# Second expert stage: the down product in fp32r, with doubled weight columns stationary and its moving values split in two

**Trace summary.** How to read it: one execution, slowest core, us unless ns; L and a number is a source line. 1 busy time by engine, 2 the same in 40 slices (tenths; PEclk the granted TensorE clock), 3 DMA queues, 4 the chain that set the end, 5 groups by cost and what they waited for, 6 DMA issues and landing times. The chain is left out here.

```text
span 1421.7 us, 32120 instructions
## 1 busy us (share of the span) xinstructions
PE 1038.4 (73%) x8682; PEld 928.4 (65%) x8683; DVE 777.6 (55%) x2925; ACT 612.1 (43%) x1351; POOL 745.3 (52%) x992
## 2 busy tenths in 40 slices
PE   1788788888833899983055555535999999999991
PEld 1667666666622777863044444424999999999991
DVE  1367677667761444442378888862444444444443
ACT  0566666666621232231075665622333333333330
POOL 1337777677763777774027777762333333333331
PEclk9888889899965555565555555556999999999995
DMA  5001010000115444443402122115444444444425
GB/s 168 2 1 31 28 31 28 28 31 29 34 38 143 128 126 129 126 129 97 162 22 70 54 57 68 56 40 192 154 159 166 157 152 156 167 158 151 155 101 183
DMA packets 85151, 138.89 MB, mean 98 GB/s; under 512 B 22950, under 2 KB 58918, under 8 KB 84582
## 3 DMA queue, kind: packets, MB, share of 16 engines
q1 hardware_dynamic: 65432, 109.41, 23.7%
q0 software_dynamic: 17920, 27.04, 5.8%
q10 hardware_dynamic: 1728, 1.60, 0.4%
HBM read 41.58 MB, written 35.49 MB: 54 GB/s over the span
## 5 line engine op out<-in xcount | busy, mean ns | idle before, releaser
L1207 POOL DMA_INDIRECT m_done<-m_y_sb,m_x_in x304 | 291.2, 958 | 358.3 <-DVE m_y_sb L1278 282.8
L1272 DVE TENSOR_TENSOR m_ht<-m_h_ps,m_silu 114x512 f32<-114x512 f32 (+1 forms) x296 | 183.3, 619 | 280.6 <-PE m_h_ps L1232 146.2
L1245 PE MATMUL m_y_ps<-m_w_down,m_ht 114*128 (+1 forms) x2048 | 297.5, 289 | 15.1 <-DVE m_ht L1272 9.6
L1265 ACT ACTIVATE m_silu<-m_h_ps 114x512 f32<-114x512 f32 (+1 forms) x296 | 160.0, 540 | 344.9 <-PE m_h_ps L1232 344.9
L1245 PEld LDWEIGHTS m_y_ps<-m_w_down,m_ht 114*128 114x128 f32 (+1 forms) x2048 | 278.8, 208 | 41.5 <-issue 41.2
L1232 PE MATMUL m_h_ps<-m_x_lo,m_w_now 128*114 128x256 f32 (+1 forms) x1024 | 304.3, 326 | 0.0
L1009 POOL DMA_INDIRECT m_sent<-m_rows,m_slot x256 | 253.4, 990 | 93.2 <-issue 77.2
L1232 PE MATMUL m_h_ps<-m_x_hi,m_w_now 128*114 128x256 f32 (+1 forms) x1024 | 277.6, 300 | 0.0
L1232 PEld LDWEIGHTS m_h_ps<-m_x_hi,m_w_now 128*114 128x114 f32 (+1 forms) x1024 | 204.0, 199 | 0.0
L1232 PEld LDWEIGHTS m_h_ps<-m_x_lo,m_w_now 128*114 128x114 f32 (+1 forms) x1024 | 204.0, 199 | 0.0
L249 POOL TENSOR_TENSOR t_sb<-t_sb,row_max 128x512 f32<-128x512 f32 x64 | 66.8, 1043 | 89.6 <-DVE row_max L384 89.6
(11 more groups left out here) (193 smaller groups left out, 1823.8 us busy)
## 6 DMA issues: line engine op xcount, KB each, us to landing
m_w_now<-m_w_up_both SPq DMA_DIRECT2D x72, 684.0 KB, 3.6
m_x_in<-m_sent SPq DMA_DIRECT2D x152, 130.0 KB, 2.6
m_w_now<-m_w_up_both SPq DMA_DIRECT2D x80, 128.0 KB
m_back<-m_done SPq DMA_DIRECT2D x32, 256.0 KB, 5.6
m_w_up_raw<-in_m_w_up SPq DMA_DIRECT2D x16, 342.0 KB, 3.2
m_done<-m_y_sb,m_x_in POOLq DMA_INDIRECT x304, 2.6
m_sent<-m_rows,m_slot POOLq DMA_INDIRECT x256, 2.4
m_sent<-m_fill_rows SPq DMA_DIRECT2D x1, 2080.0 KB, 6.3
```

The source lines that it names most:

```text
L1207: nc.gpsimd.indirect_dma_start(out=moe.done, out_offset=bass.IndirectOffsetOnAxis(ap=x_in[i][:, s, 2 * C:2 * C + 1].bitcast(U32), axis=0), ...
L1245: last = nc.tensor.matmul(y_ps[i % 2][:, s * C:(s + 1) * C], ht[k][:, c * ROWS + s * P:c * ROWS + (s + 1) * P], moe.w_down[:, bass.ds(e * ...
L1265: nc.scalar.activation(silu[b][:], h1_ps[b][0:hidden, 0:WIDE], ACT.Silu).then_inc(silu_done.sem, 1)
L1272: nc.vector.tensor_tensor(ht[k][:], h2_ps[b][0:hidden, 0:WIDE], silu[b][:], ALU.mult).then_inc(h_kept.sem, 1)
```

**Starting point.**

| what | value |
|---|---|
| time, median of 3 (lowest to highest) | 1419.55 us (1417.96 to 1420.39) |
| the profiled execution, its span | 1423.48 us, 1421.7 us |
| mean granted TensorE clock over the span | 0.765 |
| busy over the span: TensorE, VectorE, ScalarE, GpSimd | 1038.4, 777.6, 612.1, 745.3 us |
| fp32 matmuls of all down products (L1245) | 2048, 297.5 us busy |
| silu in the second expert stage, 114x512 (L1265, 1050 to 1350 us) | 158, mean 598 ns |
| `t_sb` subtraction on GpSimd, 128x512 (L249) | 64, mean 1043 ns |
| weight load of a tile in the second expert stage | 684.0 KB |

**Task.**

```python
def _L1_ffn_ref(x, router_w, w1, w2, w3):
    B, T, C = x.shape                      # C = 64, 8192 tokens
    flat = x.reshape(-1, C)
    probs = jax.nn.softmax(flat @ router_w.T, axis=-1)
    topk_probs, topk_idx = jax.lax.top_k(probs, TOP_K)          # TOP_K = 2 of 8
    topk_probs = topk_probs / (jnp.sum(topk_probs, axis=-1, keepdims=True) + 1e-09)
    ...
    h1 = jnp.einsum('nc,ehc->neh', flat, w1)
    h3 = jnp.einsum('nc,ehc->neh', flat, w3)
    h = jax.nn.silu(h1) * h3
    y = jnp.einsum('neh,ech->nec', h, w2)                       # the down product
    out = jnp.einsum('ne,nec->nc', gates, y)
    return out.reshape(B, T, C)
```

**Change tried.** The weights of the down product of the second expert stage are kept as 128 columns a chunk: 64 rounded to fp32r and 64 with the rest. They are made in the mixing stage, one piece a unit, by ScalarE and GpSimd. In the expert stage they are loaded for each tile beside the up weights. The hidden values go first to an fp32 tile, are rounded by ScalarE (`h_hi`) and subtracted by VectorE (`h_lo`), and are now the moving operand, 256 columns at a time. The product comes out transposed, its two halves in rows 0 to 63 and 64 to 127; ScalarE copies it to SBUF, and two fp32 matmuls against two stacked identities (`halves`) turn it back and add the halves. The first expert stage has one chunk and keeps its path.

```diff
@@ -742,6 +742,31 @@
                                      ).then_inc(self.lo_done.sem, 1)
 
 
+class Doubled:
+
+
+    def __init__(self, ctx, nc, sems, name, rows, blocks):
+        self.nc, self.rows, self.blocks = nc, rows, blocks
+        self.both = ctx.enter_context(nc.sbuf_tensor(name + "_both", [rows, blocks * 2 * C], F32R))
+        self.hi_done = Signal(sems, nc, name + "_hi_done", 1)
+        self.lo_done = Signal(sems, nc, name + "_lo_done", 1)
+
+    def piece(self, raw, n):
+        k = self.blocks // UNITS
+        return (columns(raw, n, k * C).rearrange("p (k c) -> p k c", c=C),
+                columns(self.both, n, k * 2 * C).rearrange("p (k a c) -> p k a c", a=2, c=C))
+
+    def act_hi(self, act, raw, n):
+        src, both = self.piece(raw, n)
+        self.nc.scalar.activation(both[:, :, 0], src, ACT.Copy).then_inc(self.hi_done.sem, 1)
+
+    def pool_lo(self, pool, raw, n):
+        src, both = self.piece(raw, n)
+        pool.wait_ge(self.hi_done.sem, self.hi_done.count(n))
+        self.nc.gpsimd.tensor_tensor(both[:, :, 1], src, both[:, :, 0].bitcast(F32), ALU.subtract
+                                     ).then_inc(self.lo_done.sem, 1)
+
+
 class Moe:
 
 
@@ -765,7 +790,12 @@
         self.sent = nc.dram_tensor(prefix + "sent", ((experts * self.REGION + experts) * ROWS, 2 * C + 2), F32).ap()
         self.done = nc.dram_tensor(prefix + "done", (self.FILL + 2 * experts * ROWS, C), F32).ap()
         self.router = Split(ctx, nc, sems, prefix + "router", experts)
-        self.w_down = sb("w_down", [hidden, experts * chunks * C])
+        self.split = chunks > 1
+        if self.split:
+            self.w_down = None
+            self.down = Doubled(ctx, nc, sems, prefix + "w_down", hidden, experts * chunks)
+        else:
+            self.w_down = sb("w_down", [hidden, experts * chunks * C])
         self.router_bias = sb("router_bias", [P, experts])
         self.number = sb("number", [P, experts])
         self.region_row = sb("region_row", [P, experts])
@@ -777,18 +807,19 @@
         self.filled = Signal(sems, nc, prefix + "filled", 16 * experts)
         self.emptied = Signal(sems, nc, prefix + "emptied", 16)
         self.listed = Signal(sems, nc, prefix + "listed", 1)
-        self.loads = [(self.w_down, "w_down"), (self.router_bias, "router_bias"), (self.number, "number")]
+        self.loads = [(self.router_bias, "router_bias"), (self.number, "number")]
         self.w_up = Stacked(ctx, nc, sems, prefix + "w_up", experts * 2 * self.HALF, UNITS)
 
     def load(self, sp, ins):
         self.router.load(sp, ins)
+        sp.dma_start(self.w_down[:], ins[self.prefix + "w_down"]).then_inc(self.loaded, 16)
         for tile, name in self.loads:
             sp.dma_start(tile[:], ins[self.prefix + name]).then_inc(self.loaded, 16)
         sp.dma_start(self.fill[:, :, 2 * C:], ins[self.prefix + "fill"].rearrange(
             "(p e) c -> p e c", p=P)[:, :, C:]).then_inc(self.loaded, 16)
 
     def wait_loaded(self, eng):
-        eng.wait_ge(self.loaded, 16 * (len(self.loads) + 1))
+        eng.wait_ge(self.loaded, 16 * (len(self.loads) + 2))
 
     def empty_tiles(self):
 
@@ -1145,7 +1176,6 @@
     GROUPS = -(-chunks // 2)
     SIDE = chunks // GROUPS
     WIDE = SIDE * ROWS
-    BEHIND = 1 if GROUPS == 1 else 2
     with ExitStack() as ctx:
         def sb(name, shape, dt=F32):
             return ctx.enter_context(nc.sbuf_tensor(prefix + name, shape, dt))
@@ -1161,20 +1191,31 @@
         w_now = [sb(f"w_now{i}", [P, 2 * HALF], F32R) for i in range(KEPT)]
         x_hi, x_lo = ([sb(f"x_{x}{i}", [P, ROWS], F32R) for i in range(4)] for x in ("hi", "lo"))
         silu = [sb(f"silu{i}", [hidden, WIDE]) for i in range(2)]
-        ht = [sb(f"ht{i}", [hidden, WIDE]) for i in range(4)]
+        if moe.split:
+            h = [sb(f"h{i}", [hidden, WIDE]) for i in range(2)]
+            h_hi, h_lo = ([sb(f"h_{x}{i}", [hidden, WIDE], F32R) for i in range(4)] for x in ("hi", "lo"))
+            down_now = [sb(f"down_now{i}", [hidden, chunks * 2 * C], F32R) for i in range(KEPT)]
+            yt = [sb(f"yt{i}", [P, ROWS]) for i in range(2)]
+            halves = sb("halves", [P, C])
+        else:
+            ht = [sb(f"ht{i}", [hidden, WIDE]) for i in range(4)]
         xt_ps = [ps("x_t_ps0"), ps("x_t_ps1")]
         h1_ps, h2_ps = [ps("h1_ps0"), ps("h1_ps1")], [ps("h2_ps0"), ps("h2_ps1")]
         y_ps = [ps("y_ps0"), ps("y_ps1")]
+        yt_ps = y_ps[1]
 
         spare = sig("x_spare", 0)
         x_loaded = [sig(f"x_loaded{i}", 16) for i in range(PASS)]
-        w_loaded = [sig(f"w_loaded{i}", 16) for i in range(KEPT)]
+        w_loaded = [sig(f"w_loaded{i}", 32 if moe.split else 16) for i in range(KEPT)]
         xt_done = sig("x_t_done")
         hi_kept, lo_kept = sig("hi_kept"), sig("lo_kept")
         h1_done, h2_done = sig("h1_done", GROUPS), sig("h2_done", GROUPS)
         silu_done = sig("silu_done", GROUPS)
         h_kept = sig("h_kept", GROUPS)
         down_done = sig("down_done", GROUPS)
+        halves_done = sig("halves_done")
+        h_hi_kept, h_lo_kept = sig("h_hi_kept", GROUPS), sig("h_lo_kept", GROUPS)
+        yt_kept, turned = sig("yt_kept"), sig("y_turned")
         y_kept = sig("y_kept")
         y_sent = moe.y_sent
 
@@ -1195,10 +1236,17 @@
 
             if not isinstance(n, int) or n >= KEPT:
                 sp.wait_ge(h2_done.sem, h2_done.count(n - KEPT))
+                if moe.split:
+                    sp.wait_ge(down_done.sem, down_done.count(n - KEPT))
             e = sp.value_load(moe.expert_at(n), min_val=0, max_val=E - 1)
             sp.dma_start(w_now[i % KEPT][:].bitcast(F32),
                          moe.w_up.both[:, bass.ds(e * (2 * HALF), 2 * HALF)].bitcast(F32)
                          ).then_inc(w_loaded[i % KEPT].sem, 16)
+            if moe.split:
+                width = chunks * 2 * C
+                sp.dma_start(down_now[i % KEPT][:].bitcast(F32),
+                             moe.down.both[:, bass.ds(e * width, width)].bitcast(F32)
+                             ).then_inc(w_loaded[i % KEPT].sem, 16)
 
         def pool_send(pool, n, q, i):
             pool.wait_ge(y_kept.sem, y_kept.count(n))
@@ -1248,6 +1296,46 @@
                         start=chunk == 0 and s == 0, stop=chunk == chunks - 1, skip_group_check=True)
             last.then_inc(down_done.sem, 1)
 
+        def pe_down_split(pe, n, i, g):
+
+            pe.wait_ge(h_lo_kept.sem, h_lo_kept.count(n, g + 1))
+            if g == 0:
+                pe.wait_ge(yt_kept.sem, yt_kept.count(n - 1))
+            k = (i * GROUPS + g) % 4
+            for c in range(SIDE):
+                chunk = g * SIDE + c
+                for x in (h_lo, h_hi):
+                    last = nc.tensor.matmul(yt_ps[:, 0:ROWS], columns(down_now[i % KEPT], chunk, 2 * C),
+                                            columns(x[k], c, ROWS), start=chunk == 0 and x is h_lo,
+                                            stop=chunk == chunks - 1 and x is h_hi)
+            last.then_inc(down_done.sem, 1)
+
+        def pe_turn(pe, n, i):
+            pe.wait_ge(yt_kept.sem, yt_kept.count(n))
+            pe.wait_ge(halves_done.sem, halves_done.count(0))
+            pe.wait_ge(y_kept.sem, y_kept.count(n - 1))
+            for t in range(SUBS):
+                last = nc.tensor.matmul(columns(y_ps[0], t, C), columns(yt[i % 2], t, P), halves[:],
+                                        start=True, stop=True)
+            last.then_inc(turned.sem, 1)
+
+        def act_keep_yt(act, n, i):
+            act.wait_ge(down_done.sem, down_done.count(n))
+            act.wait_ge(turned.sem, turned.count(n - 2))
+            nc.scalar.activation(yt[i % 2][:], yt_ps[:, 0:ROWS], ACT.Copy).then_inc(yt_kept.sem, 1)
+
+        def act_h_hi(act, n, i, g):
+            act.wait_ge(h_kept.sem, h_kept.count(n, g + 1))
+            act.wait_ge(down_done.sem, before(down_done, n, g, 4))
+            b, k = (i * GROUPS + g) % 2, (i * GROUPS + g) % 4
+            nc.scalar.activation(h_hi[k][:], h[b][:], ACT.Copy).then_inc(h_hi_kept.sem, 1)
+
+        def dve_h_lo(dve, n, i, g):
+            dve.wait_ge(h_hi_kept.sem, h_hi_kept.count(n, g + 1))
+            b, k = (i * GROUPS + g) % 2, (i * GROUPS + g) % 4
+            nc.vector.tensor_tensor(h_lo[k][:], h[b][:], h_hi[k][:].bitcast(F32), ALU.subtract
+                                    ).then_inc(h_lo_kept.sem, 1)
+
         def act_hi(act, n, i):
             act.wait_ge(xt_done.sem, xt_done.count(n))
             act.wait_ge(h2_done.sem, h2_done.count(n - 4))
@@ -1267,15 +1355,19 @@
         def dve_hidden(dve, n, i, g):
             dve.wait_ge(h2_done.sem, h2_done.count(n, g + 1))
             dve.wait_ge(silu_done.sem, silu_done.count(n, g + 1))
-            dve.wait_ge(down_done.sem, before(down_done, n, g, 4))
             b, k = (i * GROUPS + g) % 2, (i * GROUPS + g) % 4
-            nc.vector.tensor_tensor(ht[k][:], h2_ps[b][0:hidden, 0:WIDE], silu[b][:], ALU.mult
```

(39 more changed lines are left out.)

**Estimate beforehand.** TensorE was taken to bound the second expert stage, with GpSimd nearly saturated in the mixing stage before it. 1419.5 - 54 (tiles) + 4 (waits) + 6 (mixing) + 3 (fill and drain) = 1378.5, stated as 1378 us, between 1364 and 1400.

**Outcome.** Slower: a run takes 7.2% more time than it did.

The kernel with the change took 1526.77 us (median of 10 runs, 1509.53 to 1543.15) against 1419.31 us for the kernel before: 1.0716 times as long, 95% interval 1.0677 to 1.0756. The forecast was 1378 us with a range of 1364 to 1400. The profiled execution took 1529.49 us, with a span of 1527.7 us against 1421.7.

A forecast was written before the change was run, and what follows sets the result against it.

The forecast's parts named there:

- TensorE bounds the stage, and the new down part saves 0.34 us a group: Second expert stage: TensorE busy 100.00 of 100 us; down part from 0.81 to 0.47 us, a group from 1.83 to 1.40 us.
- The turn: Second expert stage, each tile: two added fp32 matmuls cost 0.41 us, plus some 0.16 us for switching.
- 54 less 4 for waits: Second expert stage: net 0.75 us a tile saved, 54 us over 72 tiles; semaphore waits of 0.05 us a tile, 4 us.
- VectorE and ScalarE stay just under TensorE: Second expert stage: VectorE and ScalarE each need about 4.3 us a tile, just under TensorE's 4.9 us.
- The weight transfers grow by half; they have two tiles' time to land: Second expert stage: larger weight loads have two tiles' time to land; no time was added for them.
- The mixing stage loses 6 us through GpSimd: Mixing stage, GpSimd nearly saturated: the new 114x192 subtraction, about 0.5 us, adds 16 times 0.4 us, 6 us.
- Filling and draining add 3 us: Longer pipeline of the second expert stage: filling and draining it adds about 3 us.
- The strongest way to the slower side: Second expert stage: hand-off gaps drop TensorE's clock to 0.50 for a fifth of tiles, about 1448 us; slower overall 0.12.

**Why the prediction was wrong.**

The main cause of the loss is the new load of the down weights, 342 KB for each of 72 tiles, made of 114 rows, together with its place ahead of the load of the token rows. A transfer of 114 rows ran on six of the 16 DMA engines: 5.1 packets in flight and 4.0 us from first to last, against 14.3 and 1.2 us for 128 rows of the same length. The token rows issued after it waited on those six engines, took 4.7 us to land and not 2.6, and TensorE waited 81.8 us for them between 1050 and 1450 us, 1.4 to 1.5 us in the tiles around 1200 us. With the load made 128 rows and its waits and order left alone, the kernel took 1405.33 us in place of 1526.77. With the token rows also loaded first it took 1374.73 us, against 1421.06 us for the kernel before.

Point by point:

- TensorE bounds the stage, and the new down part saves 0.34 us a group: right. The down part went from 0.81 to 0.47 us. In the form with 128 rows and the token rows first, TensorE was busy 100 of 100 us at clock 1.00 and most tiles took 4.92 us (4.9 forecast, 5.70 before). The turn was priced a little high, at 0.41 us and 0.16 us for switching; it took 0.36 us to the start of the next product. From the first to the last tile's output on VectorE there were 344.0 us (1004.90 to 1348.85), before 400.3 us (990.46 to 1390.78): 56 us saved, against 54 less 4 for waits.
- VectorE and ScalarE stay just under TensorE: right. With no load of down weights, and every tile using the first expert's, they were busy 88 and 80% while TensorE had no gap; that kernel took 1374.1 us.
- "The weight transfers grow by half; they have two tiles' time to land": this is the step that failed. The forecast gave the new load no term at all, and it cost 153 us (1526.77 against the 1374.1 us without it). It judged the transfer by its bytes and by its own deadline. It did not ask how a transfer of 114 rows is carried. It also overlooked that SyncE issues the token rows behind the weights, and that the added wait, for the down product of four tiles before, ends a tile later than the old one for the up product. Taken apart against the 1374.1 us: the wait kept and the load cut to a twelfth of its bytes costs 26 us (1400.54), the full load of 114 rows in eight buffers, so that the wait never holds, costs 79 us (1453.13), both together 153 us (1526.77). The 48 us above their sum were not taken apart. A likely reason, not shown, is that the wait delays the issue of the token rows and the slow transfer then delays their landing, so that the two delays fall on the same load.
- The mixing stage loses 6 us through GpSimd: right in kind, a little small in size. The subtraction took about 0.6 us between the sends and the next statistics, 16 times, and the stage grew by 9 us in the trace. With this preparation alone added to the kernel before the time was 1426.72 us against 1419.23.
- Filling and draining add 3 us: small. From GpSimd's last send to the first tile's output it was 21.0 us before (969.46 to 990.46) and 27.0 us in the best form (977.87 to 1004.90), so 6 us.
- The strongest way to the slower side, gaps by hand-offs between engines and the clock at half, named the wrong source. The clock did fall, but as a result of the waits for the loads. Where it stayed at 1.00, from 1200 to 1300 us, a tile still took about 6.6 us, and over the whole stage the mean was 6.85 us (486.5 us for 71 tiles), against 344.0 us in the best form. Over those 486.5 us the mean clock was 0.92, so it stood at 0.50 for about 78 us, and even had TensorE been busy throughout these, they would have cost 39 us. So at most 39 of the 142 us came through the clock (an estimate), and the rest from the waits themselves.

Between 1322 and 1330 us of the kernel with the change the trace shows one such fall (start:end, us, busy time of TensorE, its weight loads, VectorE, ScalarE, GpSimd, clock, DMA share, GB/s):

```profile
1324.00:1326.00 2.00, 0.30 (x3) 0.31 (x3) 1.29 (x2) 0.57 (x2) 1.70 (x2) 1.00 0.66 259
1326.00:1328.00 2.00, 2.00 (x14) 2.00 (x13) 0.42 (x1) 0.38 (x1) 0.39 (x1) 0.61 0.62 186
1328.00:1330.00 2.00, 2.00 (x12) 2.00 (x12) 0.67 (x2) 1.11 (x2) 0.00 (x0) 0.53 0.58 170
```

TensorE stood for most of two microseconds, and what it then did ran at a clock of 0.61 and 0.53.

The theory first formed on seeing the result, that order and wait were the cause and the bytes second, fell too: with the token rows put first the time was 1445.46 us, not 1400 to 1415. So did the next one, that the path was full at some 215 GB/s: with 128 rows it carried 244 and 264 GB/s.

**What to carry to other kernels.**

Price a new transfer by how it is cut as well as by its bytes: look at how many of its packets are in flight at once, and give it a number of rows that spreads over all DMA engines, even if some rows are padding (128 rows with 14 of zeros did better here than 114, with 12% more bytes). Then ask what is issued behind it on the same queue, above all small loads that the bounding engine needs next, and put those first. A wait added to one load delays every later load of that issuing engine.

**What the runs showed of the hardware.**

- A load of 342 KB in 114 rows took longer on its queue than one of 384 KB in 128 rows: 4.0 us against 1.2 us from first to last packet. As an unused copy in the kernel before, the first made 1464.58 us and the second 1421.98 us. SyncE too was slower at it: 0.83 us for the issue against 0.51 us, and the token rows' load followed 2.6 us after it (1205.64 to 1208.28), against 1.9 us (1203.94 to 1205.84). This is not what cost most of the time: with a twelfth of the bytes in 114 rows the issue took as long, and the kernel 1400.54 us.
- Packets of later loads suffer though ten engines are free of the 114-row load: the token rows have packets on all 16 engines, so their load ends with the slowest. Of its 128 packets 80 went ahead and 48 came after a pause of 0.4 us or more, in 29 of 30 loads; 2.0 were in flight against 10.0 before. The Trainium skill, page "DMA: Bandwidth & Descriptors", section "Queues, rings and completion order", says that each DMA engine consumes its descriptors in ring order. The trace agrees: the last token packet ended 0.35 to 0.44 us after the last packet of the load issued before it, in all 30.
- One wait of TensorE of 2.8 us, in the kernel before with the unused 114-row copy, was followed by about 55 us at clock 0.50 (1271.6 to 1326.2), and from 1275 to 1326 us TensorE was busy 51.00 of 51.00 us. In the kernel with the change a wait of 1.9 us was followed by 3.4 us at 0.50. What brought the clock back was not tried.
